# Statistics taken one stage earlier, normalisation as tokens come due, and the result stored by groups

## The diff under test

Second stage: after the tokens of a unit are final, VectorE takes their statistics for the third stage at once. Third stage: in turn 3 of a sequence it takes the statistics of the previous sequence, whose residual was added in turn 1; those of the last sequence come after the last residual. Both kinds of statistics now lie in `m_vo`, which the last stage needs later. Last stage: only the aggregation is left at its entry, the first sequence is normalised ahead of the first turn, the next two beside the constants, seven at the end of the first turn and six at the end of the second. The old tokens are loaded back at pass 87 of 95, into buffers of weights that are no longer needed. After each fourth finished sequence of the last layer a group is added and stored; the last four are cut in three and one.

```diff
+            def statistics_c(u):
+                dve.wait_ge(b_x_done, u + 2)
+                for t in range(u * UT, (u + 1) * UT):
+                    ins = nc.vector.bn_stats(c_st[:, t, :], x_all[:, t, :])
+                link(ins)
+                for t in range(u * UT, (u + 1) * UT):
+                    nc.vector.bn_aggr(c_mv[:, t, :], c_st[:, t, :])
...
                 nc.vector.tensor_tensor(xs, xs, bank[5][:, :].rearrange("p (t c) -> p t c", t=UT), ALU.add)\
                     .then_inc(b_x_done, 1)
+                statistics_c(u)
...
         def phase_c_vector(dve):
 
-            link = Chain(dve, c_chain, 5, 0)
-            for t in range(NT):
-                ins = nc.vector.bn_stats(c_st[:, t, :], x_all[:, t, :])
-            link(ins)
-            for t in range(NT):
-                ins = nc.vector.bn_aggr(c_mv[:, t, :], c_st[:, t, :])
-            link(ins)
+            link = Chain(dve, c_chain, 3, 0)
...
+            def statistics_d(m):
+                for t in range(TPS):
+                    at = bass.ds(m * TPS + t, 1)
+                    nc.vector.bn_stats(d_st[:, at, :].rearrange("p a c -> p (a c)"), x_all[:, at, :].rearrange("p a c -> p (a c)"))
...
+                    if t == OUT_TURN + 2 and has_second(n, left, OUT_TURN):
+                        dve.wait_ge(c_free, unit(n, left, OUT_TURN, True) + 1)
+                        statistics_d(n - 1)
...
             dve.wait_ge(c_free, unit(SEQS - 1, 0, OUT_TURN, True) + 2)
+            statistics_d(SEQS - 1)
...
-        x_kept = Local()(NT, C)
+        kept_in = wqk_stage[:, :].rearrange("p (g n c) -> p g n c", g=2, c=C)
+        x_kept = [kept_in[:, 0], kept_in[:, 1], wvt[:, :, :], wo[:, :, :]]
+        STORES = ((0, 4), (4, 8), (8, 12), (12, 15), (15, 16))
...
+            def normalise(*sequences):
+                for m in sequences:
+                    for t in range(m * TPS, (m + 1) * TPS):
+                        ins = nc.vector.tensor_scalar(x_all[:, t, :], x_all[:, t, :], d_mv[:, t, 0:1], d_rstd[:, t:t + 1],
+                                                      ALU.subtract, ALU.mult)
+                    ins.then_inc(s_normed, 1)
+
+            def add_kept(g, first, last):
+                dve.wait_ge(s_x_done, SEQS * (LAYERS - 1) + last)
+                dve.wait_ge(back[g], 16)
+                a = slice(first * TPS, last * TPS)
+                b = slice(first * TPS - g * KEEP, last * TPS - g * KEEP)
+                nc.vector.tensor_tensor(x_all[:, a, :], x_all[:, a, :], x_kept[g][:, b, :], ALU.add).then_inc(s_normed, 1)
...
-            for t in range(NT):
-                ins = nc.vector.bn_stats(d_st[:, t, :], x_all[:, t, :])
...
+            for v in (*d_xt, d_xf):
+                nc.vector.memset(v, 0.0).then_inc(s_zero, 1)
+            dve.wait_ge(s_stats, 8)
+            dve.wait_ge(kept, 16 * (NT // KEEP))
+            normalise(0)
+            nc.vector.memset(d_h[:, NF - 1, :], 1.0).then_inc(s_zero, 1)
             nc.vector.tensor_scalar(odd[:, :], odd[:, :], -1.0, None, ALU.mult).then_inc(s_stats, 1)
...
-            dve.wait_ge(kept, 16 * (NT // KEEP))
-            for t in range(NT):
-                ins = nc.vector.tensor_scalar(x_all[:, t, :], x_all[:, t, :], d_mv[:, t, 0:1], d_rstd[:, t:t + 1],
-                                              ALU.subtract, ALU.mult)
-                if t % TPS == TPS - 1:
-                    ins.then_inc(s_normed, 1)
-            dve.wait_ge(s_normed, SEQS)
-            nc.vector.memset(d_h[:, NF - 1, :], 1.0).then_inc(s_zero, 1)
-            dve.wait_ge(s_zero, ZEROS)
+            normalise(1, 2)
+            dve.wait_ge(s_zero, ZEROS)
+            dve.wait_ge(s_stats, 13)
...
+                if f - 4 == LAST:
+                    add_kept(3, SEQS - 4, SEQS - 1)
                 ffn_residual(f - 4)
                 turn_factors(f - 1)
                 turn_probabilities(f - 2, 0)
-            dve.wait_ge(s_x_done, TOTAL)
+                if f < 2:
+                    normalise(*range(3 + 7 * f, min(10 + 7 * f, SEQS)))
+                done = f - 4 - SEQS * (LAYERS - 1)
+                if done > 0 and done % 4 == 0:
+                    add_kept(done // 4 - 1, done - 4, done)
+            add_kept(3, SEQS - 1, SEQS)
...
+                if n == LAST - 8:
+                    sp.wait_ge(s_wlo, CHUNKS * LAYERS)
+                    sp.wait_ge(s_m, 4 * LAYERS)
+                    sp.wait_ge(kept, 16 * (NT // KEEP))
+                    for g in range(NT // KEEP):
+                        s = slice(g * KEEP, (g + 1) * KEEP)
+                        sp.dma_start(x_kept[g], out[s].rearrange("n p c -> p n c")).then_inc(back[g], 16)
...
+            for i, (first, last) in enumerate(STORES):
+                s = slice(first * TPS, last * TPS)
+                sp.wait_ge(s_normed, SEQS + i + 1)
+                sp.dma_start(out[s].rearrange("n p c -> p n c"), x_all[:, s, :]).then_inc(stored, 16)
...
-            for g in range(NT // KEEP):
-                s = slice(g * KEEP, (g + 1) * KEEP)
-                sp.dma_start(x_kept[:, s, :], out[s].rearrange("n p c -> p n c")).then_inc(back[g], 16)
-            for g in range(NT // KEEP):
-                s = slice(g * KEEP, (g + 1) * KEEP)
-                sp.wait_ge(s_x_done, TOTAL + g + 1)
-                sp.dma_start(out[s].rearrange("n p c -> p n c"), x_all[:, s, :]).then_inc(stored, 16)
```

More of the change, by code:

```diff
@@ L659, in build @@
         lc.at = weights_c.at
-        c_st, c_mv = lc(NT, 6), lc(NT, 2)
+        ahead = Local(0, m_vo[:, :, :].rearrange("p h c -> p (h c)"))
+        c_st, c_mv = ahead(NT, 6), ahead(NT, 2)
+        d_st, d_mv = ahead(NT, 6), ahead(NT, 2)
+        d_var, d_rstd, d_wn = ahead(NT), ahead(NT), ahead(NT)
         c_var, c_y, c_w = lc(NT), lc(NT), lc(NT)
@@ L1030, in build @@
         d_gl = ld(2, T)
-        stats = Local()
-        stats.at = ld.at
         d_h = ld(NF, T)
-        d_st, d_mv = stats(NT, 6), stats(NT, 2)
-        d_var, d_rstd, d_wn = stats(NT), stats(NT), stats(NT)
         tab_flat = tab[:, :, :, :, :].rearrange("p m k h t -> p (m k h t)")
@@ L1255, in ffn_residual @@
                 nc.vector.tensor_tensor(xs, xs, bank[6][:, 0:T].rearrange("p (t c) -> p t c", t=TPS), ALU.add).then_inc(s_x_done, 1)
-            for v in (*d_xt, d_xf):
-                nc.vector.memset(v, 0.0).then_inc(s_zero, 1)
+            def normalise(*sequences):
[10 more added lines that the diff above has]
+                nc.vector.tensor_tensor(x_all[:, a, :], x_all[:, a, :], x_kept[g][:, b, :], ALU.add).then_inc(s_normed, 1)
             for t in range(NT):
-                ins = nc.vector.bn_stats(d_st[:, t, :], x_all[:, t, :])
+                ins = nc.vector.bn_aggr(d_mv[:, t, :], d_st[:, t, :])
             ins.then_inc(s_stats, 1)
@@ L1263, in phase_d_vector @@
             nc.vector.tensor_reduce(out=eighth, in_=ident[:, :].rearrange("p (e o) -> p e o", o=4), op=ALU.add, axis=AXX).then_inc(s_stats, 1)
-            dve.wait_ge(s_stats, 2)
-            for t in range(NT):
-                ins = nc.vector.bn_aggr(d_mv[:, t, :], d_st[:, t, :])
-            ins.then_inc(s_stats, 1)
+            dve.wait_ge(s_stats, 1)
+            nc.vector.tensor_scalar(d_var, d_mv[:, :, 1], EPS, None, ALU.add).then_inc(s_stats, 1)
             nc.vector.tensor_reduce(out=odd[:, :], in_=ident[:, :].rearrange("p (e o) -> p o e", o=2)[:, 1, :], op=ALU.add, axis=AXX)\
                 .then_inc(s_stats, 1)
-            dve.wait_ge(s_stats, 4)
-            nc.vector.tensor_scalar(d_var, d_mv[:, :, 1], EPS, None, ALU.add).then_inc(s_stats, 1)
+            dve.wait_ge(s_stats, 5)
+            nc.vector.tensor_tensor(d_wn, d_rstd, d_rstd, ALU.mult).then_inc(s_stats, 1)
+            dve.wait_ge(s_stats, 6)
+            nc.vector.scalar_tensor_tensor(d_wn, d_wn, -0.5, d_var, ALU.mult, ALU.mult).then_inc(s_stats, 1)
+            dve.wait_ge(s_stats, 7)
+            nc.vector.scalar_tensor_tensor(d_rstd, d_wn, 1.5, d_rstd, ALU.add, ALU.mult).then_inc(s_stats, 1)
+            for v in (*d_xt, d_xf):
[4 more added lines that the diff above has]
+            nc.vector.memset(d_h[:, NF - 1, :], 1.0).then_inc(s_zero, 1)
             nc.vector.tensor_scalar(odd[:, :], odd[:, :], -1.0, None, ALU.mult).then_inc(s_stats, 1)
@@ L1276, in phase_d_vector @@
                                         -0.25, None, ALU.mult).then_inc(s_stats, 1)
-            dve.wait_ge(s_stats, 12)
-            nc.vector.tensor_tensor(d_wn, d_rstd, d_rstd, ALU.mult).then_inc(s_stats, 1)
+            normalise(1, 2)
+            dve.wait_ge(s_zero, ZEROS)
             dve.wait_ge(s_stats, 13)
[L1280 to L1283, removed]
-            dve.wait_ge(kept, 16 * (NT // KEEP))
-            for t in range(NT):
-                ins = nc.vector.tensor_scalar(x_all[:, t, :], x_all[:, t, :], d_mv[:, t, 0:1], d_rstd[:, t:t + 1],
-                                              ALU.subtract, ALU.mult)
-                if t % TPS == TPS - 1:
-                    ins.then_inc(s_normed, 1)
```

(31 more changed lines are left out.)

## The computation

```python
x = x + rwkv_block(_layernorm(x))             # first stage
x = x + gated_mlp(_layernorm(x))              # second stage
x = x + attention16(_layernorm(x))            # third stage: 16 heads, 256 x 256 scores
x = x + six_layers(_layernorm(x))             # last stage

def six_layers(x):
    for i in range(6):
        x = attn_layer(shift_tokens(x), Wqkv[i], q_scale[i], k_scale[i], Wo[i]) + x   # windows of 32
        x = ffn_layer(shift_tokens(x), ln_g[i], ln_b[i], W1[i], b1[i], W2[i], b2[i]) + x
    return x

def _layernorm(x):
    return (x - mean(x)) / sqrt(var(x) + 1e-5)
```

## The kernel as it stood

| | |
|---|---|
| Median of three runs | 4352.21 us |
| Profiled execution, its own time | 4348.27 us |
| Its span | 4346.5 us |
| PE busy | 3926.0 us (90%) |
| DVE busy | 3546.3 us (82%) |
| ACT busy | 2613.7 us (60%) |
| POOL busy | 2367.0 us (54%) |
| Transfers `arena<-out_x` (reload of the old tokens) | 4 of 512 KB |
| Transfers `out_x<-x_all` | 8 of 512 KB |

### One profiled run, no edit

How to read it: one execution, slowest core, us unless ns; L and a number is a source line. 1 busy time by engine, 2 the same in 40 slices (tenths; PEclk the granted TensorE clock), 3 DMA queues, 4 the chain that set the end, 5 groups by cost and what they waited for, 6 DMA issues and landing times.

```text
span 4346.5 us, 119939 instructions
## 1 busy us (share of the span) xinstructions
PE 3926.0 (90%) x47872; PEld 2718.7 (63%) x47872; DVE 3546.3 (82%) x5498; ACT 2613.7 (60%) x5504; POOL 2367.0 (54%) x2029
## 2 busy tenths in 40 slices
PE   3335998999998699999999999999999999999997
PEld 1113665666665476666776776766776766667765
DVE  6776555666666799988998899989999899989996
ACT  2333334666665566676667666666667666666665
POOL 0002000000000588887888787887888788878884
PEclk7667999999999799999999999999999999999999
DMA  3000000000000233323333243334233243233333
GB/s 101 0 0 0 1 1 1 1 0 0 0 0 15 55 92 79 77 63 89 85 70 79 65 99 79 70 70 103 65 76 78 63 102 78 63 79 72 68 79 79
DMA packets 264316, 238.79 MB, mean 55 GB/s; under 512 B 31493, under 2 KB 259978, under 8 KB 263050
## 3 DMA queue, kind: packets, MB, share of 16 engines
q1 hardware_dynamic: 263818, 231.76, 22.9%
HBM read 26.13 MB, written 4.19 MB: 7 GB/s over the span
## 4 chain that ended last, share of the span: by engine, by line
PE 76%; DVE 12%; ACT 5%; issue 3%; SPq 2%; DMA 1%; POOL 1%; DVEq 0%; ACTq 0%; POOLq 0%
PE bank L1668 14%; PE bank L1601 13%; PE bank L1686 8%; PE bank L1641 7%; PE bank L1728 5%; PE bank L609 5%; PE bank L1741 2%; PE bank L1634 2%; PE bank L939 2%; PE bank L904 2%; PE bank L928 2%; PE bank L1612 2%; PE bank L917 2%; ACT arena L838 2%; PE bank L909 2%
## 5 line engine op out<-in xcount | busy, mean ns | idle before, releaser
L1146 DVE TENSOR_TENSOR arena<-bank,tab 128x1024 f32<-128x1024 f32 x768 | 935.6, 1219 | 187.6 <-ACT arena L1371 132.3
L1526 POOL TENSOR_TENSOR arena<-arena 128x512 f32<-128x512 f32 x768 | 1009.6, 1330 | 40.7 <-DMA arena<-arena 39.5
L1371 ACT ACTIVATE arena<-bank 128x512 f32<-128x512 f32 x768 | 458.0, 596 | 523.2 <-PE bank L1601 514.1
L1668 PE MATMUL bank<-m_vo,arena 128*32 128x512 f32 x6144 | 755.2, 598 | 17.3 <-DVE arena L1239 11.0
L1601 PE MATMUL bank<-x_split,wqk_split 128*128 128x256 f32 x4608 | 717.6, 299 | 28.1 <-DVE arena L1146 14.9
L1601 PEld LDWEIGHTS bank<-x_split,wqk_split 128*128 128x128 f32 x4608 | 602.6, 191 | 175.0 <-issue 85.3
L1534 POOL TENSOR_TENSOR arena<-arena 128x256 f32<-128x256 f32 x768 | 556.4, 736 | 171.5 <-ACT arena L1371 171.4
L1395 ACT ACTIVATE arena<-bank 128x512 f32<-128x512 f32 x768 | 456.5, 595 | 187.2 <-PE bank L1668 184.5
L1543 POOL TENSOR_TENSOR arena<-arena 128x1024 f32<-128x1024 f32 x192 | 372.1, 1938 | 257.8 <-DVE arena L1194 257.8
L1549 POOL TENSOR_TENSOR arena<-arena 128x1024 f32<-128x1024 f32 x192 | 373.4, 1945 | 127.2 <-DVE arena L1207 127.0
L1641 PE MATMUL bank<-arena 128*32 128x128 f32 x12288 | 403.2, 273 | 0.0
(11 more groups left out here) (244 smaller groups left out, 7230.2 us busy)
## 6 DMA issues: line engine op xcount, KB each, us to landing
arena<-arena SPq DMA_DIRECT2D x1536, 128.0 KB, 2.5
wqk_stage<-in_wqk SPq DMA_DIRECT2D x6, 1024.0 KB, 8.6
out_x<-x_all SPq DMA_DIRECT2D x8, 512.0 KB, 5.0
wvt<-in_wvt SPq DMA_DIRECT2D x6, 512.0 KB, 4.5
wo<-in_wo SPq DMA_DIRECT2D x6, 512.0 KB, 5.6
arena<-in_wbh SPq DMA_DIRECT2D x1, 2048.0 KB, 9.6
arena<-out_x SPq DMA_DIRECT2D x4, 512.0 KB, 6.0
w<-in_w SPq DMA_DIRECT2D x6, 341.0 KB, 5.9
```

The source lines that it names most:

```text
L1146: nc.vector.tensor_tensor(d_t[c % KS].rearrange("p k h t -> p k (h t)"), bank[c % 2][:, :].unsqueeze(1).to_broadcast([P, 2, 2 * T]), tab[: ...
L1371: nc.scalar.activation(d_sq[i % 4].rearrange("p h t -> p (h t)"), bank[c % 2][:, :], ACT.Square).then_inc(s_sq, 1)
L1526: nc.gpsimd.tensor_tensor(d_rot[i // 4][:, i % 4, :, :], t[:, :, 0, :], t[:, :, 1, :], ALU.add).then_inc(s_ad, 1)
L1668: last = nc.tensor.matmul(bank[U_BANK[w]][g * WIN:(g + 1) * WIN, :], d_xt[n % 3][:, w * WIN:(w + 1) * WIN], m_vo[:, 4 * g:4 * g + 4, :].re ...
```

## A guess before measuring

Three stretches were taken as bounded by VectorE or a transfer while TensorE stands nearly still. Gains 7.4 + 10 + 12 less 0.4 (statistics left at the third stage's end), 2 and 2 gave 25 us: 4327 us, range 4320 to 4335.

## Measured

Change in run time: -0.39%.

The changed kernel took 4332.87 us, the median of seven runs (4331.88 to 4343.02), against 4352.21 us for the kernel before (seven runs, 4347.68 to 4353.67). The ratio is 0.9961 with a 95% interval of 0.9952 to 0.9971: on 4352.2 us it is 17 us faster, between 13 and 21. The forecast was a gain of 25 us (4327). The two medians lie 19 us apart; the ratio with its interval is the more careful figure. Runs of one kernel spread by some 10 us (4331.88 to 4343.02 here), so the experiments are read from the stages of their traces first and from their medians second.

What follows compares the result with a forecast made beforehand.

Steps and rivals of the forecast that it cites:

- Statistics of the third stage: Entry to the third stage: seven of eight statistics pieces hide in the second stage, 1.1 us stays; gain 7.4 us.
- Entry to the last stage: Statistics leave, only the first sequence is normalised before TensorE, which starts near 1417 instead of 1427; gain 10 us.
- Twenty-six late tiles in the filling pipeline: Last stage, first two turns: 28 remaining tiles normalised between rotary products while the pipeline fills; loss 2 us.
- Reload and additions in the last layer: Last layer: three 1.23 us additions cost part of their length, 2 MB reload competes with placing queries and keys; loss 2 us.
- The end: After the last residual: 15.9 us becomes one 0.4 us addition and one 128 KB store, about 3.5 us; gain 12 us.
- The way to a loss: VectorE pieces block TensorE 9 + 7 + 8 us, reload stalls 10 us, ending at 4357 us; slower by over 0.2%: 0.02.

## Looking back

### Why the forecast had the direction right and the size too large

**Outcome and main cause.** The change took about 17 us off 4352 (ratio 0.9961), where 25 had been forecast. The largest piece comes from the end: adding and storing the result by groups cut the stretch from the last residual to the end from 16.3 to 3.4 us, and with the old end put back alone the kernel took 4346.5 us, against 4332.9. The entry to the last stage gave 10.4 us and that to the third 4.7. The shortfall comes above all from the two pieces of late work, which stood where VectorE was needed. The tiles normalised in the filling pipeline and the reload with its additions were forecast to cost 4 us together. They cost 8.5 us in one trace of the changed kernel (5.2 in the first four turns of the last stage and 3.3 in the last layer) and 13.5 in the other (7.4 + 6.1), where TensorE's clock fell as well. With both waits taken out the trace was 10.7 us shorter than that of the changed kernel run beside it, 4.6 + 3.3 of it in these two places, and the median 5.3 us. A smaller part is the entry to the third stage, whose gain was over-estimated by 2.7 us, and in five of six traces most of what it did gain was lost again at the end of that stage, at a low clock.

**Statistics of the third stage (forecast 7.4 us): right in kind, too large.** Hiding them in the second stage was judged from VectorE's half-busy slices, and that held: its units grew by about 0.1 us each. The entry fell by 4.7 us, from 14.05 to 9.36, not 7.4, since two things had been left out of that term: a table load of ScalarE of 1.28 us that the statistics had covered, and small VectorE operations that rose from 0.20 us to between 0.3 and 0.4, with copies of GpSimd beside them. In one of the six traces with the early statistics the clock added to the gain: it was low for 3.4 us in the new entry and for 3.4 us some 20 us later, where it had been 13.7 and 3.4 us before, and the body of the stage took 649.5 us instead of 651.9. In the other five the body took 651.6 to 652.1 us, so nothing was added. With these statistics alone back at the entry the kernel took 4339.9 us, 5 to 7 us more by the ratios; but in five of the six traces the second and third stage together ended no earlier than with the old entry (1001.6 to 1001.8 us against 1001.3 and 1002.4). What the total keeps of the 4.7 us therefore stays open.

**Entry to the last stage (forecast 10 us): right.** The first normalisation may only overwrite tokens whose stores have landed. It waited 2.14 us for them, and TensorE started 10.4 us sooner, counted from the last residual of the third stage.

**Twenty-six late tiles in the filling pipeline (forecast a loss of 2 us): this step failed.** The forecast put 28 tiles in the first two turns (it is 26, as six are normalised earlier) and allowed 2 us for them without working that out. At the end of the first turn 14 of them took 7.42 us, up to 1.32 us for one: the first six took 5.3 us, while GpSimd was adding. GpSimd's own operations were not slower (1.26 us), but it then waited 3.35 us for the rotary product queued behind the tiles, and TensorE for it. Turns 1 to 4 took 104 to 108 us in the five traces with the tiles there, against 99.0 before. With the same seven sequences normalised at the start of that turn, 2.5 us after the first transposes instead of 12, while GpSimd and VectorE both waited for ScalarE, the 14 tiles took 3.68 us and the four turns 100.6. The other 12 tiles, at the end of the second turn, met a GpSimd that was idle nearly all the time and took 3.47 us. The Trainium skill, page "SBUF — State Buffer", section "Who interferes with whom", has VectorE and GpSimd share one pair of ports as an exclusive lock: whoever starts first has it for the whole instruction, and tensor_scalar is among the operations that can need it. The trace agrees: single tiles lasted 0.34 us alone and as long as a GpSimd addition, 1.3 us, beside one.

**Reload and additions in the last layer (forecast a loss of 2 us): this step failed too.** The loss was expected from three additions and from 2 MB of traffic, and neither mattered. What cost was the order: the reload was issued when the first addition was already due, its first 512 KB took 4.3 us, and VectorE stood still for 3.6 us with all that was queued behind. That turn took 32.5 us instead of 29.2, and 35.2 to 35.4 in the two traces in which TensorE's clock also fell for 6.8 us behind the pause. Issued two passes earlier, the reload cost nothing that a turn shows, and the turn took 29.21 us. That the reload needed a look at when its target was wanted, and not only at its bandwidth, could have been read from the diff.

**The end (forecast 12 us): right, 13.0 us measured.** One addition of 0.42 us and one store of 128 KB are left. The totals keep less of it: with the old end put back alone the kernel lost 9 to 10 us by the ratios, as the reload's wait in the last layer goes away with the new end.

**What was not in the sum at all: the clock.** The third stage's end took 47.0 us in one trace of the changed kernel and 51.15 in another, at a granted clock of 0.89 and 0.57. It was low for 13.7 us there in five of the six traces with the early statistics, and in neither of the two with the old entry (47.6 and 46.2 us). So in five of six traces the shorter entry went with a loss of 3.6 to 5 us later. Why the stage's end then meets the low clock was not shown; the work in it is the same, and this stays open. Six single turns in the eight traces lasted 1.5 us longer at other places of the long stage, each with 3.4 us at 1.2 GHz; they add to the spread of 10 us among runs.

**The way to a loss.** The forecast's strongest case against itself had VectorE's new pieces stand in TensorE's way for 9 us in the second stage, 7 in the third and 8 in the early turns of the last, and the reload stall a turn or two by 10. The second stage grew by 0.8 us (288.9 to 289.7) and the body of the third by nothing that stands out (649.5 to 652.1 us against 651.9 and 652.0); the early turns did lose 5.2 to 7.4 us and the reload's turn 3.3 to 6.1. So half of that case came true.

### What to carry to other kernels

Work moved into "idle" time has to fit the place in two respects: what the neighbour on a shared resource does at that moment, and who waits behind it in the same in-order queue. Look for a stretch in which the engine and its rival both wait, and put it there. A transfer that is taken out of the tail has to be issued well before its data is wanted, since an engine that waits for it in order stops everything behind it: here the first 512 KB took 4.3 us to land, and an issue two passes earlier removed the wait. Compare such variants by the durations of stages and turns in their traces; a gain of 0.1% drowns in the totals.

### What the runs showed of the hardware that was not expected

A tensor_scalar of VectorE over 128 x 128 float32 elements took 0.34 us by itself and up to 1.32 us beside GpSimd's additions. At the entry to the last stage a much smaller one met a plain memset of GpSimd in the changed kernel:

```profile
1400.61 3.94 POOL L1572 MEMSET arena<- 128x4608 f32 x1 [696.47 <-DVEq L163]
...
1402.95 2.11 DVE L1290 TENSOR_SCALAR m_vo<-m_vo 128x32 f32<-128x32 f32 x1
...
1404.49 0.54 POOL L1573 MEMSET arena<- 128x512 f32 x1
```

The operation on 32 elements a partition took 0.18 us before; here it ended only when the memsets had, after 2.11 us. It cost nothing, as the stores of the old tokens landed later still.

The same program met TensorE's low clock (1.2 GHz) at the end of the third stage for 3.4 us in one trace and 13.7 us in another, and that stretch took 47.0 and 51.15 us. A pause of TensorE of about 3 us late in the last stage, with the clock at 2.4 GHz before it, was followed by 6.8 us at 1.2 GHz in two of four traces and by none in the other two. The Trainium skill, page "TensorE: Matmul & The Clock Gate", section "HAM oscillation — how this bites in real kernels", tells of a matmul kernel that loses time again and again because idle gaps bring the clock down. The two traces with the fall agree (35.2 and 35.35 us for the turn); the two without it took 32.4 and 32.5.
